# A transformer layer whose second-half query, key and first value projections are issued one slice at a time, with new places for every step

### What does this kernel compute?

```python
# per core: one sequence of 1024 rows x 256, 16 heads of 16; SCALE = 1/127; hidden 768
qkv = x @ W_qkv.T
q, k, v = (split(t) for t in jnp.split(qkv, 3, axis=-1))
scores = jnp.einsum('bhqd,bhkd->bhqk', q, k) / math.sqrt(D_HEAD)
mask = jnp.tril(jnp.ones((T, T), dtype=bool))
attn = jax.nn.softmax(jnp.where(mask, scores, -jnp.inf), axis=-1)
out = jnp.einsum('bhqk,bhkd->bhqd', attn, v)
x = _layernorm(x + out.transpose(0, 2, 1, 3).reshape(B, T, d) @ W_proj.T)
gate, up = x @ (w_gate * SCALE).T, x @ (w_up * SCALE).T
x = _layernorm(x + (silu(gate) * up) @ (w_down * SCALE).T)
```

### Which lines change?

The second half's query and key projections are issued in two steps for each output, one contraction slice of 128 each (`qh`, then `qk`), and the first half's values in two steps for each bank, one tile each (`vh`, then `v`). All numbers of the place tables are new. The value products of a key slot follow its scores by a lag of its own (`LAGS`, one entry for each of 54 slots, in place of `PV_LAG`), and `PAIRED` now lists key slots, where it listed rounds. The last three products that spread the maxima of the input over the partitions move ahead of the second slice of the first key projection. Round 8 is divided on GpSimd, and the hidden products of units 5 and 8 go from GpSimd to VectorE, that of unit 2 the other way.

```diff
@@ -34,13 +34,14 @@
 
 SCALE_ON_DVE = {('l1', 1, 1), ('l2', 0, 0), ('l2', 1, 0), ('l2', 1, 1)}
 PARTS_ON_POOL = {(1, 0), (1, 1)}
-DIVIDE_ON_POOL = {0, 1, 2, 4, 5, 7, 9, 10}
+DIVIDE_ON_POOL = {0, 1, 2, 4, 5, 7, 8, 9, 10}
 KEPT_BY_ACT = {(0, 0), (1, 1)}
 RESIDUAL_ON_PE = {('dn', 1), ('pj', 0)}
-HIDDEN_ON_POOL = {1, 5, 8}
+HIDDEN_ON_POOL = {1, 2}
 WARM_UP = 19
-PV_LAG = 2
-PAIRED = {0, 3, 4}
+LAGS = [2, 2, 2, 2, 2, 2, 2, 2, 2, 2, 2, 2, 2, 2, 2, 2, 3, 2, 2, 2, 2, 2, 2, 2, 2, 2, 2, 2, 2, 2, 2, 2, 2, 2, 2, 2, 2,
+    2, 3, 2, 3, 2, 3, 2, 1, 2, 2, 1, 2, 2, 2, 2, 3, 2]
+PAIRED = {2, 6, 7, 8, 11, 12, 15, 17, 18, 20, 23, 27, 29, 30, 31, 32, 34, 35, 38, 39, 40, 41, 42, 44, 47, 49}
 NARROW = 2
 LO_ON_DVE = {5}
 HEAD_ROUNDS = [(g, 0, 4) for g in range(4)] + [(g, 4, 4) for g in range(3)] + [(3, 6, 2), (3, 4, 2)]
@@ -49,45 +50,44 @@
 
 
 
-MAXIMA = [
-    (-3.891, -3.65, -2.148), (-2.364, -2.196, -1.012), (-0.92, -0.067, 0.137), (0.113, 0.571, 1.106),
-    (1.062, 2.311, 3.155), (3.229, 4.105, 4.659), (4.663, 5.117, 5.535), (5.517, 5.906, 6.235),
-    (6.238, 6.798, 7.294),
-]
-TURNED = [-1.627, 0.075, 0.966, 2.063, 3.416, 4.81, 5.792, 6.675, 7.386]
-SPLIT = [0.129, 0.615, 0.635, 0.684, 0.292, 0.046, 0.113, 0.117, 0.66]
-NORMALIZED = [0.005, 0.013, 0, 0.005, 0.094, 0.059, 0.069, 0.005, 0.115]
-TURN_A = [1.244, 0, 0.447, 0, 0.028]
-
-QK_FIRST = [(-18.173, -14.88), (-13.734, -10.044)]
-PARTS = [((-12.685, -12.636), (-10.65, -9.896)), ((-6.138, -4.842), (-1.795, -1.522))]
-V_FIRST = [-4.056, -1.852]
-CHOSEN = [((-9.436, -8.172), (-8.205, -7.949)), ((-9.117, -4.296), (-8.807, -3.558))]
-LOAD_FIRST = [-8.537, -7.256]
-QK_SECOND = [(-9.509, -5.938), (-2.504, -1.576)]
-V_SECOND = [-1.211, -0.293, -0.149, 3.415]
+MAXIMA = [(-4.316, -3.79, -3.618), (-3.361, -1.943, -1.071), (-1.154, -0.118, 0.263), (0.177, 0.583, 1.191), (1.064,
+    2.305, 3.128), (3.188, 4.116, 4.651), (4.611, 5.115, 5.524), (5.493, 5.936, 6.273), (6.259, 6.811, 7.092)]
+TURNED = [-1.628, -0.014, 0.997, 1.505, 3.485, 4.773, 5.766, 6.67, 7.226]
+SPLIT = [0.156, 4.184, 0.309, 0.068, 0.566, 0.068, 0.163, 0.372, 0.129]
+NORMALIZED = [0, 0, 0, 0, 0.087, 0.029, 0.035, 0, 0.032]
+TURN_A = [1.307, 0, 0.414, 0.245, 0.007]
+
+QK_FIRST = [(-24.652, -14.256), (-14.966, -13.922)]
+PARTS = [((-18.814, -13.895), (-16.472, -10.831)), ((-10.427, -5.362), (-3.03, -0.816))]
+V_FIRST = [(-3.985, -3.678), (-3.815, -3.647)]
+CHOSEN = [((-11.879, -11.848), (-11.696, -9.445)), ((-10.742, -6.833), (-11.441, -5.721))]
+LOAD_FIRST = [-7.69, -3.155]
+QK_SECOND = [((-8.705, -6.788), (-6.342, -4.975)), ((-2.152, -2.135), (-1.828, -1.323))]
+V_SECOND = [-1.34, -0.659, -0.257, 3.665]
 LOAD_FFN = [4.3]
-LOAD_SECOND = [0.883, 1.942, 4.107, 1.402]
-
-PROJECT_FIRST = [(4.244, 4.281), 8.269, 9.212]
-PROJECT = [(4.264, 4.354), 8.411, 9.428]
-NORM_1 = [(4.544, 5.37), 8.66, 9.897]
-TURN_X1 = [(5.318, 5.323), 8.806, 10.342]
-GATES = [(5.686, 5.701), (6.023, 6.077), (6.133, 6.286), (6.318, 6.642), (7.214, 7.251), (7.162, 7.634)]
-HIDDEN = [0.129, 0.017, 0.114, 0, 0.171, 0.087]
-GATE_HALVES = [(9.384, 9.41, 9.47, 9.528, 9.882, 10.018), (10.729, 11.766, 12.026, 13.225, 14.817, 15.654)]
-HIDDEN_HALVES = [(0, 0.001, -0.001, 0.274, 0.346, 0.322), (1.905, 1.498, 2.244, 1.62, 2.288, 6.223)]
-RESIDUAL = [10.344, 12.139]
-DOWNS = [((7.5, 8.156), (8.247, 8.841)), (10.384, 10.894), (19.032, 23.282)]
-NORM_2 = [(7.442, 11.405), 16.062, 23.936]
+LOAD_SECOND = [-0.666, 2.721, 0.189, 3.414]
+
+PROJECT_FIRST = [(4.251, 4.26), 8.278, 9.055]
+PROJECT = [(4.259, 4.328), 8.46, 9.599]
+NORM_1 = [(4.495, 5.427), 8.602, 9.946]
+TURN_X1 = [(5.308, 5.33), 8.778, 10.74]
+GATES = [(5.701, 5.702), (5.978, 6.119), (6.131, 6.293), (6.304, 6.645), (6.972, 7.311), (7.124, 7.717)]
+HIDDEN = [0.012, -0.035, -0.104, -0.064, 0.104, -0.035]
+GATE_HALVES = [(9.333, 9.345, 9.689, 9.723, 9.726, 9.81), (10.771, 10.87, 13.059, 14.08, 15.454, 17.34)]
+HIDDEN_HALVES = [(0.131, 0.209, 0.061, 0.117, 0.559, 0.481), (3.509, 3.632, 1.603, 2.793, 5.425, 4.267)]
+RESIDUAL = [10.134, 19.881]
+DOWNS = [((7.876, 7.953), (8.244, 8.822)), (10.738, 10.777), (26.315, 26.339)]
+NORM_2 = [(7.618, 11.724), 21.305, 29.88]
 
 
 def key_of(step):
 
     if step[0] == "pk":
         return key_of(("pj",) + step[1:])
-    if step[0] == "pa":
+    if step[0] in ("pa", "qh"):
         return ("qk",) + step[1:3]
+    if step[0] == "vh":
+        return ("v",) + step[1:2]
     if step[0] == "dx":
         return ("dn",) + step[1:3]
     if step[0] in ("gw", "hw"):
@@ -150,10 +150,12 @@
 
     for m in range(2):
         place(two(1706, "qk", 0, m), QK_FIRST[m])
-        place(two(1706, "qk", 1, m), QK_SECOND[m])
+        for b in range(2):
+            place([(853, ("qh", 1, m, b)), (853, ("qk", 1, m, b))], QK_SECOND[m][b])
         for c in range(2):
             place(two(1, "pa", c, m), PARTS[c][m])
-    place(two(1706, "v", 0), V_FIRST)
+    for b in range(2):
+        place([(853, ("vh", 0, b)), (853, ("v", 0, b))], V_FIRST[b])
     for g, stretches in enumerate(CHOSEN):
         for which, stretch in enumerate(stretches):
             place(two(430, "sl", g, which), stretch)
@@ -168,9 +170,9 @@
         steps = []
         for k, (m, _) in enumerate(flat):
             if m == n:
-                steps += scores(k) + (values(k - PV_LAG) if k >= PV_LAG else [])
-        place(steps + [step for k in range(len(flat) - PV_LAG, len(flat)) for step in values(k)] * (n == rounds - 1),
-              (n, n + 1))
+                steps += scores(k) + [step for j in range(len(flat)) if min(j + LAGS[j], len(flat) - 1) == k
+                                      for step in values(j)]
+        place(steps, (n, n + 1))
         steps = [((cols * COLS + masked * MASK) * heads, ("max", n, u))
                  for u, (cols, masked, heads) in enumerate(units[n])]
         start, middle, end = MAXIMA[n]
@@ -207,7 +209,7 @@
             place([(853, ("gw", 1, b, hc))], (at, at))
             place([(1, ("hw", 1, b, hc))], (at + HIDDEN_HALVES[k][hc], at + HIDDEN_HALVES[k][hc]))
     order = [step for *_, step in sorted(placed, key=lambda x: x[:2])]
-    for first in [step for step in order if step[0] == "st" and step[1] in PAIRED and step[3] in (0, 2)]:
+    for first in [step for step in order if step[0] == "st" and flat.index(step[1:3]) in PAIRED and step[3] in (0, 2)]:
         second = first[:3] + (first[3] + 1,)
         if second in order:
             order.remove(second)
...
@@ -300,9 +307,9 @@
                 pe += (cols * COLS + masked * MASK) * heads
                 dve = max(dve, pe + 100) + 65 + heads * cols * 134
             else:
-                pe += pe_cost[kind]
+                pe += 853 if kind == "qk" and step[1] else pe_cost[kind]
                 dve = max(dve, pe + 100) + dve_cost[kind]
-            if kind == "max" or kind not in ("gu", "gw", "dx", "pk", "qk") and (b == 1 or single(step)):
+            if kind == "max" or kind not in ("gu", "gw", "dx", "pk", "qk", "qh", "vh") and (b == 1 or single(step)):
                 dve += 1240 * (kind == "dn")
                 free[pair_of[key][0]] = dve + 100
                 dve += 2600 * (kind in ("pj", "dn"))
...
@@ -1267,18 +1274,18 @@
             for _ in range(WARM_UP):
                 pe.matmul(ps[:, O_BANK, :], spare_rows[:, Q, 0:P], spare_rows[:, Q, :], start=True, stop=True)
 
-            def queries_or_keys(c, m, b):
+            def queries_or_keys(c, m, b, slices):
                 step = ("qk", c, m)
-                if (m, b) == (0, 0):
+                if (m, b) == (0, 0) and 0 in slices:
                     if c == 0:
                         pe.wait_ge(wqk_loaded, 16)
                     else:
                         pe.wait_ge(x_loaded_first, 16)
                     pe.wait_ge(x_loaded[c], 16)
-                if b == 0:
+                if b == 0 and 0 in slices:
                     wait_free(pe, step)
                 cols = slice(b * D + m * P, b * D + (m + 1) * P)
-                for kc in range(KC):
+                for kc in slices:
                     if (c, m, b, kc) == (0, 0, 0, 1):
                         pe.wait_ge(ident_step, 2)
                         pe.wait_ge(tiny_set, 1)
@@ -1289,14 +1296,12 @@
                         pe.wait_ge(maxima_done, 1)
                         spread_maxima([W_MAX])
                     if (c, m, b, kc) == (0, 0, 1, 1):
-                        pe.wait_ge(maxima_done, 2)
-                        spread_maxima([X_MAX.start])
+                        pe.wait_ge(maxima_done, 4)
+                        spread_maxima(range(X_MAX.start, X_MAX.stop)).then_inc(maxima_step, 1)
                     last = pe.matmul(ps[:, pair_bank(step, b), :], wqkv[:, kc, cols], x_t[c][:, kc, :],
                                      start=kc == 0, stop=kc == KC - 1)
-                last.then_inc(ready_of(step), 1)
-                if (c, m, b) == (0, 0, 1):
-                    pe.wait_ge(maxima_done, 4)
```

(39 more changed lines are left out.)

### Where does the old version spend its time?

One profiled execution on the slowest core, in us unless ns is written; L12 is line 12 of the kernel. 1 busy time (PEld: TensorE's weight loads), 2 busy tenths in 40 slices (PEclk: granted clock), 3 DMA queues, 4 the chain that ended last, 5 costly groups with the idle time before them and its releaser, 6 DMA issues.

```text
span 189.6 us, 3923 instructions; the slowest of 8 cores (188.0 to 189.6 us)
## 1 busy us (share of the span) xinstructions
PE 171.8 (91%) x1518; PEld 80.9 (43%) x1518; DVE 141.7 (75%) x224; ACT 106.8 (56%) x224; POOL 81.1 (43%) x144
## 2 busy tenths in 40 slices
PE   7599889997999989898999999999999999998980
PEld 2253256454432333352224342323243454786860
DVE  3347368798999999989999969686692066796672
ACT  3006622318687484935779676988778565235340
POOL 7600071441553531306492125554716623279751
PEclk9999999999999999999999999999999999999996
DMA  3950344854353003002920000000000001000111
GB/s 104 252 194 3 86 143 108 349 181 147 104 111 120 3 0 104 12 0 30 175 49 0 3 0 2 5 0 0 1 3 3 3 0 54 5 0 0 59 55 55
DMA packets 8253, 11.97 MB, mean 63 GB/s; under 512 B 812, under 2 KB 5676, under 8 KB 8108
## 3 DMA queue, kind: packets, MB, share of 16 engines
q1 hardware_dynamic: 7804, 10.55, 17.4%
q0 software_dynamic: 432, 1.18, 3.7%
HBM read 8.65 MB, written 4.19 MB: 68 GB/s over the span
## 4 chain that ended last, share of the span: by engine, by line
PE 65%; DVE 15%; ACT 6%; POOL 4%; DMA 4%; issue 4%; POOLq 0%; SPq 0%; DVEq 0%
PE ps L1436 16%; DVE row_max L1099 8%; PE ps L1294 8%; PE ps L1416 6%; PE ps L1491 6%; PE ps L1369 6%; ACT probs L943 5%; DMA x_t<-in_x_t 4%; PE ps L1536 4%; PE ps L1409 3%; PE ps L1455 3%; PE ps L1375 3%; DVE row_max L1095 3%; POOL all_parts L835 2%; PE ps L1341 2%
## 5 line engine op out<-in xcount | busy, mean ns | idle before, releaser
L1099 DVE TENSOR_REDUCE row_max<-ps 128x2 f32<-128x1024 f32 (+1 forms) x64 | 71.1, 1148 | 10.9 <-PE ps L1375 6.0
L943 ACT ACTIVATE probs<-ps 128x512 f32<-128x512 f32 (+1 forms) x104 | 51.5, 573 | 15.3 <-PE ps L1416 14.9
L1436 PE MATMUL ps<-probs,v_ones 128*32 128x512 f32 (+3 forms) x432 | 41.8, 462 | 0.3
L1369 PE MATMUL ps<-stack 64*128 64x512 f16 (+3 forms) x192 | 34.6, 328 | 2.8 <-DVE row_max L1099 1.3
L939 ACT ACTIVATE probs<-ps 128x512 f32<-128x512 f32 (+1 forms) x56 | 26.6, 527 | 13.8 <-PE ps L1409 13.6
L771 POOL TENSOR_SCALAR_AFFINE_SELECT probs<-probs 128x512 f32<-128x512 f32 x32 | 20.2, 635 | 31.3 <-ACT probs L943 25.4
L1416 PE MATMUL ps<-stack 64*128 64x512 f16 (+1 forms) x104 | 26.5, 368 | 3.3 <-ACT probs L943 2.6
L1375 PE MATMUL ps<-above_parts,ident_parts 64*128 64x128 bf16 x256 | 18.2, 216 | 0.0
L1369 PEld LDWEIGHTS ps<-stack 64*128 64x128 f16 x192 | 9.8, 93 | 19.1 <-issue 8.4
L1294 PE MATMUL ps<-x_t,wqkv 128*128 128x512 f32 x32 | 15.7, 608 | 2.0 <-DMA x_t<-in_x_t 2.0
L1095 DVE TENSOR_REDUCE row_max<-ps 128x4 f32<-128x1024 f32 (+1 forms) x16 | 15.1, 951 | 2.9 <-PE ps L1375 2.8
(11 more groups left out here) (132 smaller groups left out, 256.6 us busy)
## 6 DMA issues: line engine op xcount, KB each, us to landing
stack<-qk_rows SPq DMA_DIRECT2D x12, 256.0 KB, 3.7
qk_rows<-all_parts SPq DMA_DIRECT2D x9, 256.0 KB
x_rows<-in_x_rows SPq DMA_DIRECT2D x1, 1024.0 KB, 8.0
out_x<-x_t SPq DMA_DIRECT2D x4, 256.0 KB, 2.1
qk_rows<-spare_rows SPq DMA_DIRECT2D x3, 256.0 KB
wqkv<-in_w_qkv SPq DMA_DIRECT2D x1, 512.0 KB, 5.3
x_t<-in_x_t SPq DMA_DIRECT2D x1, 512.0 KB, 7.7
x_t<-in_x_t SPq DMA_DIRECT2D x2, 256.0 KB, 7.9
```

The source lines that it names most:

```text
L943: act.activation(tile[:, j, 0:w], ps[:, 4 + use % BANKS, 0:w], ACT.Exp, scale=scale_of_exp).then_inc(exp_done, 1)
L1099: dve.tensor_reduce(maxima[:, half, :, p, column], banks[:, :, 0:w], AX.X, ALU.max).then_inc(free_of(step), 1)
L1369: last_of_bank.append(pe.matmul(ps[:, pair_bank(step, i), c0:c0 + w], stack[g][rows, c, Q, p, tile_cols(qt % TILES)], stack[g][rows, half, ...
L1436: last = pe.matmul(ps[32 * j:32 * j + 32, O_BANK, c0:c0 + w * P], v_ones[:, kt, g * HG + j, :], probs[slot_count[n, s] % RING][:, j, 0:w * ...
```

### How long did it take before?

| | before |
|---|---|
| median of 3 runs | 191.42 us (191.4 to 191.5) |
| the profiled execution: its own time | 191.37 us |
| its span, slowest core (core 5) | 189.6 us |
| spans of the cores | 188.0 to 189.6 us |
| TensorE busy | 171.8 us (91%) |
| VectorE busy | 141.7 us (75%) |
| ScalarE busy | 106.8 us (56%) |
| GpSimd busy | 81.1 us (43%) |
| chain that ended last | TensorE 65%, VectorE 15%, ScalarE 6%, GpSimd 4%, DMA 4%, issue 4% |

### What did the forecast say?

VectorE (row maxima, 50 to 60 us) and TensorE (110 to 120 us) were taken to share the limit, so only waits could shrink. Start 1.2 + tail 0.3 + 0.2 - middle 0.5 = 1.2 us gain: 190.2 us, range 188.8 to 191.6.

### What happened to the run time?

Change in run time: -1.0%.

| | before | after |
|---|---|---|
| median of 9 runs | 191.42 us | 189.55 us |
| ratio, with 95% interval | | 0.9899 [0.9887, 0.9910] |
| span of the profiled execution, slowest core | 189.6 us | 187.8 us (core 6) |
| TensorE busy | 171.8 us | 172.6 us |
| VectorE busy | 141.7 us | 142.6 us |

The change is 1.87 us faster; 1.2 us was forecast. Two of the new kernel's nine runs, at about 212 us, were disturbed: they are in its median of 189.55 us but not in the ratio, and the median of the other seven is 189.19 us. Lines have moved: L1294 is L1301 now, L1095 L1102, L1099 L1106, L1369 L1375, L1416 L1422, L1436 L1442, L1320 L1325.

A forecast was written before the change was run, and what follows sets the result against it.

The forecast's parts named there:

- The spread of the input maxima comes 0.9 us earlier: Start: the last spread, ending at 14.37 us, moves ahead of one query or key slice, about 0.9 us earlier.
- the bound: Start: the bound on VectorE, released when the last spread of the input maxima ends at 14.37 us.
- The halves shorten the gaps in which VectorE starves: Start: TensorE's blocks of about 2 us are cut in two, shrinking VectorE's gaps by perhaps half, 0.9 us.
- The two gaps: Start: gaps of 0.72 and 1.15 us in which VectorE starves while TensorE runs blocks of about 2 us.
- The middle gives nothing on balance: Middle: new lags, pairs and places bring nothing on balance, very uncertain; 0.5 us taken off for waits they make.
- The reading that the work of neither engine changes: Whole kernel: VectorE's and TensorE's work stays the same, so time can only come out of waits.
- The tail gives 0.5 us: Tail: 0.3 us from a hidden product leaving GpSimd, 0.2 us from residual products moving behind the gates.
- The two items: Tail chain: GpSimd's hidden product of 0.74 us, moved to VectorE, and residual products of 0.87 us, moved behind all gates.
- The way to the other side: Start: finely cut first values and earlier maxima take TensorE's time from scores, giving 192.2 us; slower had chance 0.19.

### Why the time fell, and where the prediction was right and wrong

**The main cause is the new order in the middle of attention: the places of the row maxima from round 2 on (with their turning and splitting, and the second half's values and loads), the lags of the value products, and the pairs of scores that stand side by side.** TensorE runs its last value product 2.01 us earlier after the landing of the input (151.49 against 153.50 us), and the time fell by 1.87 us. With the opening put back to the old one all of the gain stayed (189.11 us), and the stretch from the turning of round 0 to the last value product took 106.55 us with either opening, against 108.34 before. With the old places of the maxima the kernel took 192.64 us, with the old pairs 191.22, with the old lags 190.73, with old lags and pairs 192.95, against 189.55 for the new kernel and 191.4 to 191.7 for the kernel before, measured beside them. No one of the three is the cause alone: with the old places of the maxima, or with old lags and pairs, the kernel is slower than the old one, with the old pairs level with it, and with the old lags it keeps 0.65 us of the gain. What each brings is seen in part. The pairs: the scores wait 1.6 us for exponentials in place of 2.6 (2.7 with the old pairs put back). The lags: the value products stand in 47 unbroken blocks in TensorE's order in place of 52, and their records cover 1.1 us less of its time; with the old lags put back both are as before. The places: with the old ones put back TensorE waited 3.6 us for row maxima, against 1.9 in the new kernel and 2.4 before. The new gates of the first half and the hidden product moved there were not separated; with them in place, but old lags and pairs, the kernel was slower than before.

**The total was near by luck: the errors in its terms offset each other.** Forecast were 190.2 us, a gain of 1.2 us, made of 1.2 for the opening, 0.5 for the tail, and 0.5 lost in the middle. Measured to the last value product, the opening gave nothing and the middle 2.0 us, and the tail behind it gave nothing.

- *The spread of the input maxima comes 0.9 us earlier*: right, the bound came 0.85 us earlier after the landing. But the first row maximum came only 0.15 us earlier, and with the earlier spread on the old opening not at all (15.40 us after the landing, as before).
- *The halves shorten the gaps in which VectorE starves, and the opening gives 1.2 us*: **this is the step that failed**. The two gaps did shrink, from 0.72 to 0.28 and from 1.15 to 0.80 us. The new opening alone gave nothing (ratio 1.0017 [0.9978, 1.0057]). VectorE's gaps were there while TensorE was nearly full: it was busy for 14.93 of the 16 us from 24 to 40 us. A block cut in two moves the gaps and makes no room: VectorE was busy for 12.46 of these 16 us before and for 12.30 after. It also takes more of TensorE: a block of four such products held it for about 1.92 us to the next one's start, two blocks of two for about 1.06 us each. In the new opening TensorE was idle 0.72 us less and busy 0.78 us more.
- *The middle gives nothing on balance, and 0.5 us is taken off for its waits*: wrong in size and sign. On the old opening it was worth 2.3 us at the last value product (151.17 against 153.50), 1.6 us of it less idle time and 0.7 us less busy time of TensorE. The row that hinted at it, the scores' wait for exponentials, was on the page before and was not weighed. The reading that the work of neither engine changes also missed that the same products can hold TensorE for more or less time, by the number of blocks.
- *The tail gives 0.5 us*: it gave nothing that the time shows, 21.43 against 21.34 us from the last value product to TensorE's last. The two items did leave the chain, and the wait for the turning of the last block grew from 0.69 to 1.25 us, as the forecast said of the product moved to VectorE. Whether the new middle needs the new tail is open: the run meant to test it put the old places of the gates around the new place of the last block's projection, which is neither tail. It took 192.26 us (ratio 1.0022), because this wait was then about 2.2 us and the clock fell behind it on some cores.
- *The way to the other side*, first values cut finely between the first maxima: it did not come. With the new opening alone, the stretch from the turning of round 0 to the last value product took 108.34 us, as before, so the exponentials and value products behind it did not suffer. Joining all the halves again (queries, keys and values) took 0.64 us off TensorE's busy time, but it then idled 2.8 us more, and the kernel took 191.91 us.

The Trainium skill, "Perfetto Trace Analysis", section "Identifying the Most-Contended Engine", warns that TensorE's busy share does not tell how near it is to its limit, since pipelined products look smaller in a trace. The runs agree in this form: busy time moved by over 2 us (144.75 to 146.91) between kernels with the same products.

### What carries over to other kernels?

Before cutting blocks of one engine finer to feed another, look whether the feeding engine has idle time in that very stretch; with 14.93 of 16 us busy there was little room, and the cuts cost as much as they saved. Test a part of a tuned order both alone and taken out, and read a loss on taking it out with care, since it may be the misfit of old and new places and not the part's worth: the opening gave nothing alone and cost nothing taken out, while the places of the maxima taken out lost more than the whole gain. Before such a run, check the order of the steps around the cut; one table left new put two more half blocks of gates ahead of a projection, and the wait behind it was 2.2 us in place of 1.25. When cores start at different times, line the traces up at a common event: then differences of 0.3 us show that the spans of single cores hide.

### What did the hardware show?

- The clock of TensorE. With the old tail but the new place of the last projection it was idle for about 2.2 us in one piece, and behind that the granted clock fell on three cores of eight to 0.50, the lower of its two levels (1.2 GHz; windows of 2 us average 0.50 to 0.71), while five kept 2.4 GHz through the same stretch. With gaps of 1.25 us, in the new kernel, all eight kept it. A wait of 2.2 us cost such a core about 1.7 us more than the others. The Trainium skill, "TensorE: Matmul & The Clock Gate", section "What's actually happening", says that recent activity sets this clock and that the window it is judged by runs freely, not from the kernel's start. That fits one gap having two outcomes; what decided between them on these cores was not tested.
- Spread between cores. From the landing to the turning of round 0, the kernel before took 45.16 to 45.25 us on all eight cores, and the kernel with the old opening put back 44.62 to 44.84. With the new opening it was 44.64 to 45.75 us, and up to 46.86 in the kernel with the old tail's places. A copy of the first values by ScalarE, which started 19.3 us after the landing before, started 20.2 to 21.9 us after it, and on the slowest core TensorE waited 0.89 us for it (the row at 31.64). On core 2 of the kernel with the old tail's places it was a load of row maxima, for which TensorE waited 1.9 us. Why these come late with the new opening was not tried.
- Switching blocks costs TensorE time that counts as busy. With the lags all 2 again, and nothing else changed but the turning of one round, the value products stood in 52 blocks in place of 47, and TensorE was busy for 0.82 us more up to the last value product (146.26 against 145.44 us).
